# A GRU graph network on 8 cores: new orders of the work on all engines, a bias sum placed earlier, the two halves of the last graph exchanged at the end

## The edit

The five order lists of the engines are written anew. In TensorE's, `unite(0)` stands ahead of the first gather, there are 5 warm-up matmuls in place of 4 after `flip(0)`, `conv_y(0)` comes after `flip_last(1)`, one more `keep_up(1)` stands between the two halves' flips, and the second half of graph 3 is convolved first. On GpSimd `add_bias(0)` stands ahead of `root2(0)` and the last units, not at the end. On VectorE the last two results are exchanged, and two small steps of the first normalisation (with the counts in `VE1` and `MINUS_MEAN1` that answer to them) and a few splits have other places. On ScalarE the degree sums (`sum_adj`) are spread differently and `copy_g(1)` stands ahead of `scale_y(0)`. The functions themselves are unchanged, as is the queue that issues loads and stores. The diff, cut to both ends of the lists:

```diff
-        VE1, MINUS_MEAN1, H0 = (5, 5, 6, 5), (None, None, 5, 6), (6, 6, None, None)
+        VE1, MINUS_MEAN1, H0 = (5, 5, 5, 5), (None, None, 6, 6), (6, 6, None, None)
...
-            warm_up(10); flip(0); warm_up(4); r_h(0); hn(0); flip(1); gather_hi(0); gather_lo(0); unite(0)
-            z_h(0); r_h(1); z_h(1); gather_hi(1); gather_lo(1); flip(2); r_hi(0); r_lo(0); z_p(0); r_hi(1)
-            new_p(0); z_p(1); r_lo(1); gather_hi(2); gather_lo(2); hn(1); flip(3); new_p(1); r_h(2); z_h(2)
...
-            gather_hi(18); flip(19); gather_lo(18); new_p(17); z_h(17); z_p(17); flip_end(0); r_h(18); r_hi(18)
-            r_lo(18); new_p(18); gather_hi(19); hn(18); z_h(18); gather_lo(19); z_p(18); flip_end(1); hn(19)
-            r_h(19); r_hi(19); r_lo(19); z_h(19); z_p(19); new_p(19); flip_end(2); keep_up(2); conv_g(0)
-            keep_up(1); flip_last(0); conv_y(0); flip_last(1); conv_g(1); conv_g(2); conv_y(1); conv_y(2)
-            conv_g_last(0); conv_g_last(1); conv_y_last(0); conv_y_last(1)
+            warm_up(10); flip(0); warm_up(5); z_h(0); r_h(0); flip(1); unite(0); gather_hi(0); gather_lo(0)
+            r_h(1); hn(0); z_h(1); gather_hi(1); gather_lo(1); flip(2); z_p(0); r_hi(0); r_lo(0); r_hi(1)
+            new_p(0); z_p(1); gather_hi(2); r_lo(1); z_h(2); gather_lo(2); flip(3); new_p(1); hn(1)
...
+            new_p(17); z_p(17); flip_end(0); r_h(18); r_hi(18); r_lo(18); hn(18); gather_hi(19); gather_lo(19)
+            new_p(18); z_h(18); z_p(18); flip_end(1); hn(19); r_h(19); r_hi(19); r_lo(19); z_h(19); z_p(19)
+            new_p(19); flip_end(2); keep_up(2); conv_g(0); keep_up(1); flip_last(0); keep_up(1); flip_last(1)
+            conv_y(0); conv_g(1); conv_g(2); conv_y(1); conv_y(2); conv_g_last(1); conv_g_last(0)
+            conv_y_last(1); conv_y_last(0)
...
-            v_high(); t_high(0); first_n_hi(0); first_n_hi(1); t_high(1); p_high(0); u_high(0); norm1(2)
-            p_high(1); first_n_hi(2); t_high(2); reset_gate(0); update_gate(0); norm1(3); reset_gate(1)
...
-            relu_h2(0); candidate(19); copy_g(0); relu_h2(1); relu_h2(2); scale_y(0); copy_g(1); copy_g(2)
-            scale_last_h2(); scale_y(1); copy_last_g()
+            v_high(); first_n_hi(0); t_high(0); sum_adj(0, 0); first_n_hi(1); t_high(1); u_high(0); p_high(0)
+            norm1(2); first_n_hi(2); p_high(1); t_high(2); update_gate(0); reset_gate(0); norm1(3)
...
+            reset_gate(19); update_gate(19); relu_h2(0); candidate(19); copy_g(0); relu_h2(1); relu_h2(2)
+            copy_g(1); scale_y(0); copy_g(2); scale_last_h2(); scale_y(1); copy_last_g()
...
-            stats1(0); moments1(0); add_eps(0); norm1(0); stats1(1); moments1(1); add_eps(1); stats1(2)
-            t_low(0); first_n_lo(0); norm1(1); edges(0); moments1(2); bias_rz(); negate_mean(2); add_eps(2)
-            first_n_lo(1); t_low(1); edges(1); p_low(0); stats1(3); u_low(0); moments1(3); add_eps(3)
...
-            reset_h(17); new_h(16); t_low(19); add_in(17); p_low(18); conv_x2(0); new_part(17); stats2(0)
-            last_result(0); last_result(1)
+            stats1(0); moments1(0); add_eps(0); norm1(0); stats1(1); moments1(1); stats1(2); add_eps(1)
+            first_n_lo(0); t_low(0); moments1(2); norm1(1); bias_rz(); add_eps(2); edges(0); negate_mean(2)
+            first_n_lo(1); t_low(1); edges(1); stats1(3); p_low(0); moments1(3); u_low(0); add_eps(3); edges(2)
+            negate_mean(3); p_low(1); first_n_lo(2); t_low(2); reset_h(0); edges(3); add_in(0); first_n_lo(3)
...
+            reset_h(17); new_h(16); add_in(17); p_low(18); conv_x2(0); new_part(17); stats2(0); new_h(17)
+            last_result(1); last_result(0)
...
-            old_part(15); old_part(16); h_low(18); old_part(17); h_low(19); root2(0); old_part(18); add_bias(1)
-            shift2_of(0); old_part(19); root2(1); shift2_of(1); root2(2); shift2_of(2); add_bias(3); root2(3)
-            add_bias(2); add_bias(0); result(0); result(1)
+            old_part(15); h_low(18); old_part(16); h_low(19); old_part(17); add_bias(0); root2(0); old_part(18)
+            add_bias(1); shift2_of(0); old_part(19); root2(1); shift2_of(1); root2(2); shift2_of(2); add_bias(3)
+            root2(3); add_bias(2); result(0); result(1)
```

More of the change, by code:

```diff
@@ L385, in _ @@
             pe.wait_ge(warm_ready, 1)
-            warm_up(10); flip(0); warm_up(4); r_h(0); hn(0); flip(1); gather_hi(0); gather_lo(0); unite(0)
-            z_h(0); r_h(1); z_h(1); gather_hi(1); gather_lo(1); flip(2); r_hi(0); r_lo(0); z_p(0); r_hi(1)
-            new_p(0); z_p(1); r_lo(1); gather_hi(2); gather_lo(2); hn(1); flip(3); new_p(1); r_h(2); z_h(2)
-            r_hi(2); unite(1); r_lo(2); z_p(2); gather_hi(3); hn(2); gather_lo(3); new_p(2); flip(4); r_h(3)
-            z_h(3); r_hi(3); hn(3); gather_hi(4); flip(5); gather_lo(4); r_lo(3); z_p(3); new_p(3); gather_hi(5)
@@ new lines, in _ @@
+            r_h(1); hn(0); z_h(1); gather_hi(1); gather_lo(1); flip(2); z_p(0); r_hi(0); r_lo(0); r_hi(1)
+            new_p(0); z_p(1); gather_hi(2); r_lo(1); z_h(2); gather_lo(2); flip(3); new_p(1); hn(1)
+            gather_hi(3); gather_lo(3); r_h(2); unite(1); r_hi(2); r_lo(2); hn(2); z_p(2); new_p(2); r_h(3)
+            r_hi(3); flip(4); r_lo(3); z_h(3); z_p(3); gather_hi(4); hn(3); gather_lo(4); flip(5); new_p(3)
+            r_h(4); z_h(4); gather_hi(5); unite(2); r_hi(4); r_lo(4); hn(4); gather_lo(5); z_p(4); new_p(4)
@@ new lines, in _ @@
+            flip(6); r_h(5); hn(5); r_hi(5); r_lo(5); z_h(5); z_p(5); gather_hi(6); flip(7); gather_lo(6)
+            new_p(5); r_h(6); hn(6); gather_hi(7); z_h(6); flip(8); r_hi(6); r_lo(6); gather_lo(7); new_p(6)
+            z_p(6); r_h(7); flip(9); gather_hi(8); r_hi(7); r_lo(7); gather_lo(8); new_p(7); z_h(7); hn(7)
+            z_p(7); unite(3); r_h(8); gather_hi(9); hn(8); r_hi(8); gather_lo(9); r_lo(8); z_h(8); z_p(8)
+            new_p(8); r_h(9); flip(10); r_hi(9); z_h(9); r_lo(9); z_p(9); hn(9); flip(11); gather_hi(10)
@@ new lines, in _ @@
+            gather_lo(10); new_p(9); gather_hi(11); r_h(10); flip(12); gather_lo(11); z_h(10); r_hi(10)
+            r_lo(10); hn(10); z_p(10); gather_hi(12); r_h(11); gather_lo(12); r_hi(11); z_h(11); new_p(10)
+            flip(13); r_lo(11); new_p(11); hn(11); z_p(11); gather_hi(13); unite(4); r_h(12); gather_lo(13)
+            r_hi(12); r_lo(12); z_h(12); new_p(12); hn(12); z_p(12); flip(14); r_h(13); r_hi(13); r_lo(13)
+            z_h(13); gather_hi(14); hn(13); gather_lo(14); z_p(13); flip(15); r_h(14); r_hi(14); hn(14)
@@ new lines, in _ @@
+            r_lo(14); new_p(13); gather_hi(15); flip(16); new_p(14); gather_lo(15); z_h(14); z_p(14); hn(15)
+            r_h(15); r_hi(15); r_lo(15); gather_hi(16); z_h(15); gather_lo(16); new_p(15); flip(17); z_p(15)
+            r_h(16); r_hi(16); hn(16); r_lo(16); z_h(16); flip(18); gather_hi(17); new_p(16); gather_lo(17)
+            z_p(16); gather_hi(18); r_h(17); flip(19); r_hi(17); r_lo(17); hn(17); gather_lo(18); z_h(17)
+            new_p(17); z_p(17); flip_end(0); r_h(18); r_hi(18); r_lo(18); hn(18); gather_hi(19); gather_lo(19)
@@ L507, in store @@
                 act.dma_start(out[c], y[c][:]).then_inc(stored, 16)
-            v_high(); t_high(0); first_n_hi(0); first_n_hi(1); t_high(1); p_high(0); u_high(0); norm1(2)
-            p_high(1); first_n_hi(2); t_high(2); reset_gate(0); update_gate(0); norm1(3); reset_gate(1)
-            t_high(3); p_high(2); candidate(0); first_n_hi(3); update_gate(1); u_high(1); candidate(1)
-            reset_gate(2); update_gate(2); p_high(3); t_high(4); h_high(4); sum_adj(2, 1); h_high(5); t_high(5)
-            reset_gate(3); p_high(4); candidate(2); update_gate(3); u_high(2); reset_gate(4); p_high(5)
@@ L529, in _ @@
-            scale_last_h2(); scale_y(1); copy_last_g()
+            v_high(); first_n_hi(0); t_high(0); sum_adj(0, 0); first_n_hi(1); t_high(1); u_high(0); p_high(0)
+            norm1(2); first_n_hi(2); p_high(1); t_high(2); update_gate(0); reset_gate(0); norm1(3)
+            first_n_hi(3); update_gate(1); t_high(3); reset_gate(1); p_high(2); candidate(0); sum_adj(1, 0)
+            p_high(3); u_high(1); reset_gate(2); candidate(1); update_gate(2); h_high(4); t_high(4)
+            reset_gate(3); h_high(5); update_gate(3); t_high(5); p_high(4); candidate(2); sum_adj(2, 1)
@@ new lines, in _ @@
+            candidate(3); u_high(2); reset_gate(4); h_high(6); p_high(5); update_gate(4); t_high(6)
+            sum_adj(1, 1); reset_gate(5); candidate(4); update_gate(5); h_high(7); t_high(7); p_high(6)
+            candidate(5); h_high(8); t_high(8); reset_gate(6); p_high(7); h_high(9); update_gate(6); t_high(9)
+            candidate(6); reset_gate(7); p_high(8); sum_adj(0, 1); u_high(3); update_gate(7); candidate(7)
+            reset_gate(8); p_high(9); update_gate(8); h_high(10); t_high(10); candidate(8); h_high(11)
@@ new lines, in _ @@
+            reset_gate(9); t_high(11); update_gate(9); p_high(10); sum_adj(3, 0); t_high(12); p_high(11)
```

(49 more changed lines are left out.)

## The program it belongs to

```python
def gru_cell(m, h, w_ih, w_hh, b_ih, b_hh):
    gi = m @ w_ih.T + b_ih; gh = h @ w_hh.T + b_hh
    i_r, i_z, i_n = split(gi, 3); h_r, h_z, h_n = split(gh, 3)
    r = sigmoid(i_r + h_r); z = sigmoid(i_z + h_z)
    n = tanh(i_n + r * h_n)
    return (1 - z) * n + z * h

# x (32, 256, 128), adj (32, 256, 256), five layers of weight (5, 128, 128)
A = (adj != 0); h = relu(layernorm(x))
for l in range(5):
    m = einsum('bnd,de->bne', h, weight[l])
    h = gru_cell(einsum('bij,bid->bjd', A, m), h, ...)
x = x + h * mask
h = relu(layernorm(x))
d = (sum(adj, -1) + 1e-5) ** -0.5
out = x + (d[:, None] * adj * d) @ (h @ weight1) + bias
```

## Baseline

| | value |
|---|---|
| time, median of 3 runs | 82.5 us |
| profiled execution: its own time | 82.64 us |
| its span on the slowest core (all cores 80.3 to 80.8) | 80.8 us |
| granted TensorE clock of the cores | 0.996 to 1.0 |
| TensorE matmul (PE) busy | 75.6 us, 93% |
| VectorE (DVE) / ScalarE (ACT) / GpSimd (POOL) busy | 63.1 / 58.1 / 44.0 us |
| DMA in the chain that ended last | 7% |

### One profiled run, no edit

How to read it: one execution, slowest core, us unless ns; L and a number is a source line. 1 busy time by engine, 2 the same in 40 slices (tenths; PEclk the granted TensorE clock), 3 DMA queues, 4 the chain that set the end, 5 groups by cost and what they waited for, 6 DMA issues and landing times.

```text
span 80.8 us, 1902 instructions; the slowest of 8 cores (80.3 to 80.8 us)
## 1 busy us (share of the span) xinstructions
PE 75.6 (93%) x568; PEld 71.3 (88%) x568; DVE 63.1 (78%) x202; ACT 58.1 (72%) x163; POOL 44.0 (54%) x71
## 2 busy tenths in 40 slices
PE   4997999999999999999999999999999999999920
PEld 4987799989999999989999899999999999776810
DVE  0459998999699876868898589967869999987530
ACT  6123579889889897989889888796689646687500
POOL 3056329769171872186336523769736369669920
PEclk9999999999999999999999999999999999999999
DMA  0949899600000000000000000000000000000061
GB/s 17 196 146 295 269 306 293 232 13 0 0 4 0 0 8 0 0 4 0 0 0 8 0 0 0 0 4 0 8 0 0 0 0 0 0 8 0 0 205 54
DMA packets 2889, 4.19 MB, mean 52 GB/s; under 512 B 320, under 2 KB 1600, under 8 KB 2880
## 3 DMA queue, kind: packets, MB, share of 16 engines
q1 hardware_dynamic: 2736, 3.94, 17.0%
q10 hardware_dynamic: 144, 0.13, 0.5%
HBM read 3.55 MB, written 0.52 MB: 50 GB/s over the span
## 4 chain that ended last, share of the span: by engine, by line
PE 84%; DMA 7%; SPq 2%; DVE 1%; issue 1%
DMA adjs<-adj 7%; PE ps_p L244 6%; PE ps_p L254 6%; PE ps_t L227 5%; PE ps_p L350 4%; PE ps_t L208 3%; PE ps_in L283 3%; PE ps_in L284 3%; PE ps_in L288 3%; PE ps_z L288 3%; PE ps_z L273 3%; PE ps_r L283 3%; PE ps_hn L273 3%; PE ps_z L283 3%; PE ps_r L273 3%; PE ps_r L274 3%
## 5 line engine op out<-in xcount | busy, mean ns | idle before, releaser
L798 POOL TENSOR_TENSOR zh<-z_g,h 128x256 f32<-128x256 f32 x20 | 15.0, 751 | 20.2 <-ACT z_g L464 20.2
L791 POOL TENSOR_TENSOR h_lo<-h,h_hi 128x256 fp32r<-128x256 f32 x16 | 11.7, 737 | 3.0 <-ACT h_hi L452 3.0
L604 DVE SCALAR_TENSOR_TENSOR rhn<-ps_hn,wr,r_g 128x256 f32<-128x256 f32 x20 | 9.6, 480 | 2.8 <-ACT r_g L458 1.8
L464 ACT ACTIVATE z_g<-ps_z,b_rz 128x256 f32<-128x256 f32 x19 | 9.0, 475 | 2.4 <-PE ps_z L288 2.2
L458 ACT ACTIVATE r_g<-ps_r,b_rz 128x256 f32<-128x256 f32 x19 | 9.0, 475 | 1.8 <-PE ps_r L288 1.5
L611 DVE TENSOR_TENSOR ps_in<-ps_in,rhn 128x256 f32<-128x256 f32 x20 | 8.5, 427 | 1.0 <-PE ps_in L288 0.5
L448 ACT ACTIVATE p_hi<-ps_p 128x256 fp32r<-128x256 f32 x20 | 7.6, 382 | 2.2 <-PE ps_p L254 2.2
L617 DVE SCALAR_TENSOR_TENSOR ps_in<-z_g,ps_in 128x256 f32<-128x256 f32 x19 | 8.1, 424 | 1.5 <-ACT ps_in L469 1.4
L469 ACT ACTIVATE ps_in<-ps_in,wr 128x256 f32<-128x256 f32 x20 | 8.9, 443 | 0.4 <-DVE ps_in L611 0.3
L597 DVE TENSOR_TENSOR p_lo<-ps_p,p_hi 128x256 fp32r<-128x256 f32 x20 | 8.3, 417 | 0.5 <-ACT p_hi L448 0.3
L244 PE MATMUL ps_p<-edge,n_hi 128*128 128x256 f32 x40 | 8.2, 287 | 0.2 <-DVE edge L563 0.2
(11 more groups left out here) (148 smaller groups left out, 259.6 us busy)
## 6 DMA issues: line engine op xcount, KB each, us to landing
adjs<-adj SPq DMA_DIRECT2D x4, 256.0 KB, 6.3
adjts<-adj_t SPq DMA_DIRECT2D x4, 256.0 KB, 7.9
xs<-x SPq DMA_DIRECT2D x4, 128.0 KB, 4.1
out<-y SPq DMA_DIRECT2D x3, 128.0 KB, 2.2
wf<-w_first SPq DMA_DIRECT2D x1, 256.0 KB, 6.1
wm<-w_rest SPq DMA_DIRECT2D x1, 256.0 KB, 6.9
wt<-w_tail SPq DMA_DIRECT2D x1, 196.0 KB, 7.5
wr<-w_recur SPq DMA_DIRECT2D x1, 195.0 KB, 3.0
```

The lines of the kernel that those rows point to most:

```text
L464: nc.scalar.activation(z_g[graph(k)][:], z_bank[k][:, 0:N], ACT.Sigmoid, bias=b_rz[:, 1:2]).then_inc(z_done, 1)
L604: nc.vector.scalar_tensor_tensor(rhn[c][:], ps_hn[:, 0:N], b_hh[:, 2:3], r_g[c][:], ALU.add, ALU.mult).then_inc(rhn_done, 1)
L791: nc.gpsimd.tensor_tensor(h_lo[c][:], h[c][:], h_hi[c][:].bitcast(F32), ALU.subtract).then_inc(h_lo_done, 1)
L798: nc.gpsimd.tensor_tensor(zh[c][:], z_g[c][:], h[c][:], ALU.mult).then_inc(zh_done, 1)
```

## Expected

TensorE was taken to bound the kernel, full from about 10 to 70 us, so only the ends could move the time: 82.5 + 0.15 (start) + 0.25 (end) = 82.9 us, between 82.3 and 83.6 us.

## Measured

The edit saved 0.66% of the run time.

| | before | after |
|---|---|---|
| time, median | 82.56 us (82.19 to 83.38, 7 runs) | 82.16 us (81.87 to 82.37, 7 runs) |
| ratio, 95% interval | | 0.9934, 0.9905 to 0.9962 |
| span of the slowest core (all cores) | 80.8 (80.3 to 80.8) | 80.2 (79.1 to 80.2) |

The kernel became faster by 0.66%. Ratios and averages of runs leave out the few, 3 of 42 of the kernel before, in which a core had a lower granted clock and a span some 3 us longer. The head of the page after, slowest core (core 1): busy time and the tenths of TensorE and DMA. The clock row is full in every slice, as before.

The account below looks back on a forecast made before the run.

Parts of the forecast that it names:

- the earlier stores win nothing: End: GpSimd's earlier bias sum brings graphs 0 and 1's stores forward, but the last store follows graph 3's last result; no gain.
- the strongest way to the other side: Earlier flip brings graph 3's normalisation forward 0.2 us, last landing saves 0.3, start free: 82.0 us; faster by over 0.5%: 0.15.
- The finish: Last 10 us: flip first, `conv_y(0)` behind it, `conv_g(1)` begins at about 72.45 instead of 72.19, handed on: +0.25 us.
- The exchange of the halves: End: exchanging the order of graph 3's two halves was claimed to be even, with no effect on the time.
- The start: First 10 us: `unite(0)` ahead of the first gather waits for `wf` until about 9.16, everything behind it queues: +0.15 us.
- no gap opened in the middle: Risk, about 10 to 70 us: orders not followed could open a gap in full TensorE, reaching 83.6 us.

## Looking back

### Why the prediction was wrong

Forecast were 82.9 us, slower, between 82.3 and 83.6; measured were 82.16 us, faster by 0.66% (0.38 to 0.95%).

**The step that failed: the earlier stores win nothing.** The prediction argued that the bias sum of graph 0, moved into an idle stretch of GpSimd, only brings the stores of graphs 0 and 1 forward, and that the end is set by the last store, which follows the last result. The premise is right (the store of graph 2, queued behind that of graph 0, came forward as well) and the conclusion isn't: a store's landing isn't a constant. Before, the four stores were issued within 1.2 us of each other; now the last is issued 1.2 us or more behind the other three, and it lands sooner. This is the main cause of the outcome. With the bias sum alone moved in the kernel before, the time fell from 82.67 to 82.12 us (ratio 0.991), the last result came no earlier relative to the work ahead of it, and the stretch from it to the end of the span fell from 2.73 to 2.18 us on the mean of the cores. With the bias sum alone put back in the kernel after, the ratio to the kernel before was 1.0003 and that stretch 2.69 us. With the stores of graphs 0 and 1 left out of the kernel before, it was 2.19 us (ratio 0.9951). The prediction had named a shorter landing of the last store, by 0.3 us, as part of the strongest way to the other side; it was worth 0.55, and it belonged into the sum.

The trace of before held the sign of it: on its slowest core the landings ran from 1.8 to 2.6 us, and on core 3 the last store took 2.7 us to land. I took the landing as a fixed price and never asked what a store costs alone (1.7 us on most cores). The Trainium skill, in "DMA: Bandwidth & Descriptors", section "Queues, rings and completion order", says that the semaphore increment of a transfer is an ordered write that lands only after every earlier write of that DMA engine, across its queues. On core 5 the last packets ended at 79.16 us before and 79.13 after, and the span at 80.6 and 79.9: the landing was told later though the packets were not later, which fits such an order and doesn't prove it. The core's own writes alone don't seem to explain the wait. With the stores close together the spans of two neighbouring cores (0 and 1, 2 and 3, and so on) rise and fall together over 68 executions (correlation 0.62 to 0.69, 0.03 between other cores), and with the last store apart they don't (-0.40 to 0.16, over 29). In one such kernel, with nothing but the flip moved, a core with its four stores as close as before had its last one landed in 1.8 us. So the two cores of a pair seem to delay each other; no run changed the stores of one core alone, so that, and where on the way to the memory they meet, is open.

**The finish, forecast 0.25 us longer, was 0.13 shorter** (7.99 to 7.86 us from the first graph convolution to the last result). The prediction saw rightly that `conv_y(0)` no longer fits ahead of the second flip and that `conv_g(1)` starts later, by 0.19 us relative to `conv_g(0)` (2.39 to 2.58). It then let "the matmuls behind it hand it on". They don't: `conv_g(2)` had waited for ScalarE's `relu_h2(2)` (72.26 + 0.88 = 73.14, the weights loaded at 73.21 after 0.32 us idle). The matmul row of 2.15 us for `conv_g(1)` and `conv_g(2)` hides that wait inside a merged row; after, the row is 1.92 us and the idle time 0.17. The delay was paid out of slack, and the earlier flip was a small gain: moved alone, it took the finish to 7.92 us. The exchange of the halves accounts for some 0.02 us, by rows of one profile at a lower clock; what the rest comes from is open.

**The start, forecast 0.15 us longer, was a real risk but not a constant.** The prediction took the landing of `wf` on one core, 6.1 us, for all. It took 5.1 to 6.6 us over the cores in the profile before and 4.7 to 5.8 in that of after, where TensorE waited for it on no core. The weight product ahead of the first gather, moved alone, made the stretch from the first gate matmul to the first graph convolution 0.16 us longer on the mean of the cores of one profile, with waits for `wf` of 0.07 to 0.27 us on four cores and none on four; its ratio was 1.0006 (0.9978 to 1.0034). In the profile after, seven of eight cores had 61.82 to 61.88 us for this stretch and one 62.11, on the mean 0.19 us less than before, not more. With the same TensorE order and the bias sum put back the mean was 62.13 us, as one core waited 0.45 us for `wf` and another 0.44 ahead of a later gather. Where nothing was waited for, the new orders give some 0.15 us (61.85 against 62.00 us); the product moved alone gave at most 0.04 of it, and the rest wasn't traced to a call.

**What held:** TensorE stays full between 12 and 68 us in both, and no gap opened in the middle; the exchange of the halves is even as far as could be read (0.02 us); with everything but the bias sum new, the time was that of before, ratio 1.0003.

### What to carry to other kernels

Where a kernel ends in stores, the landing of the last one belongs into the sum, and it depends on what was stored just ahead of it, by the core and, it seems, by its neighbour: move earlier results out as soon as an idle engine can finish them, even if none of them is the last. A small sum that sits late in an idle engine's list for no reason is the cheapest thing to move; here one call on GpSimd, moved alone, gave a ratio of 0.991, and the new orders of five engines without it 1.0003. And before a delay is handed down a chain, look inside merged rows for the wait that will swallow it.

### What the runs showed of the hardware

- Four stores of 128 KB issued within 1.2 us land in 1.8 to 2.7 us, the last of them after 1.9 to 2.7 us on the eight cores before (1.8 to 2.7 over four such kernels); a last store of the same size issued 1.2 us or more behind the others lands in 1.70 to 1.77 us on the eight cores after, and in 1.70 to 1.90 with the bias sum alone moved. In the burst the 16 DMA engines were full at 326 to 354 GB/s. The Trainium skill, "DMA: Bandwidth & Descriptors", "Specifications", states about 358 GB/s as the memory's limit for a core, which these rates stay under.
- On core 5 the delay lay not in moving the bytes but behind them: the transfers ended within 0.03 us of the same time, the landing took 0.8 us longer in the burst.
- The delay in the burst goes with the pair of neighbouring cores (0 and 1, 2 and 3, 4 and 5, 6 and 7): their spans correlate at 0.62 to 0.69 with the stores close together and at -0.40 to 0.16 with the last store apart.
- A load of 256 KB that was issued at 3.0 to 3.1 us in each profile (`wf`) landed after 4.7 to 6.6 us, from core to core and from one profile to the other.
